# Sharing TensorE's rows between a column product of one batch and a row product of the next

## The edit

`qs` and `ks` are one tile each for both parities: an even batch holds its 48 rows of parts and the 3 rows of maxima in partitions 0 to 63, an odd one in 64 to 127. Each product therefore takes 64 partitions. The column product of batch b and the row product of batch b+1 use different halves, and the program issues them in turn, block by block, where it had issued all columns of a head and then all rows. To let each half be loaded by one DMA, every part is stored to the scratch once for each product that uses it: 12 stores of 128 KB for a batch where there were 6, and 3 DMAs for each half of the heads where there were 7. The room that becomes free goes to an eighth probability buffer, and one memset of `qs` and one of `ks` fall away in the preparation.

```diff
-QRUNS = [(0, 0, 3), (1, 0, 2), (2, 0, 1)]
-KRUNS = [(0, 1, 3), (0, 1, 2), (0, 0, 1)]
-HALF_DMAS = len(QRUNS + KRUNS) + 1
-MROW = 96
+QPARTS = [0, 0, 0, 1, 1, 2]
+KPARTS = [0, 1, 2, 0, 1, 0]
+TERMS = len(QPARTS)
+ROWG = P // 2
+HALF_DMAS = 3
+MROW = TERMS * HD
...
-NPB = 7
-
-PBUF = [0, 1, 2, 3, 4, 5, 6, 0, 1, 2, 3, 4, 5, 6, 2, 3]
-PFREE = {0: -2, 1: -1, 2: 0, 7: 1, 11: 2, 14: 3}
+NPB = 8
...
-        qs = [c.sb(f"qs{i}", [P, H, SEQ], BF16) for i in range(2)]
-        ks = [c.sb(f"ks{i}", [P, H, SEQ], BF16) for i in range(2)]
+        qs, ks = c.sb("qs", [P, H, SEQ], BF16), c.sb("ks", [P, H, SEQ], BF16)
...
+            def store_parts(m, par, which, part):
+
+                sp.wait_ge(s[f"part_{'qk'[which]}"], m * 3 + part + 1)
+                for t, used in enumerate((QPARTS, KPARTS)[which]):
+                    if used == part:
+                        sp.dma_start(scratch[par, which, t].rearrange("d h n -> h d n"),
+                                     qkp[which][:, part]).then_inc(s[f"{'qk'[which]}_written"], 16)
+
             def load_half(m, par, half):
 
                 heads = slice(HH * half, HH * (half + 1))
-                for which, (dst, runs) in enumerate(((qs[par], QRUNS), (ks[par], KRUNS))):
-
-                    sp.wait_ge(s[f"{'qk'[which]}_written"], (m + 1) * 48)
-                    t = 0
-                    for first, stride, count in runs:
...
-                        sp.dma_start(dst[HD * t:HD * (t + count), heads, :], of).then_inc(s[f"half{half}_loaded{par}"], 16)
-                        t += count
+                for which, dst in enumerate((qs, ks)):
+
+                    sp.wait_ge(s[f"{'qk'[which]}_written"], (m + 1) * 16 * TERMS)
+                    of = scratch[par, which, :, :, heads, :].rearrange("t d h n -> (t d) (h n)")
+                    sp.dma_start(dst[ROWG * par:ROWG * par + TERMS * HD, heads, :], of).then_inc(s[f"half{half}_loaded{par}"], 16)
...
-            def rows(n, par, h):
...
-            def cols(b, par, h):
...
+            def products(b, like, h):
+
+                par = like % 2
+                mine, other = slice(ROWG * par, ROWG * (par + 1)), slice(ROWG * (1 - par), ROWG * (2 - par))
+                has_cols, has_rows = 0 <= like < NB, 0 <= like + 1 < NB
+                n = b + 1
...
+                for i in range(3):
+
+                    for x, ((cblk, col, width), (rblk, rcol, rwidth)) in enumerate(zip(COLBANKS[i], ROWBANKS[i])):
+                        if has_cols:
+                            if x == 0 and not (isinstance(b, int) and b == 0 and h == 0):
+                                pe.wait_ge(s["exp_done"], b * (3 * H) + 3 * (h - 1) + i + 1)
+                            nc.tensor.matmul(col_ps[i][:, col:col + width], ks[mine, h, P * cblk:P * (cblk + 1)],
+                                             qs[mine, h, P * cblk:P * cblk + width], start=(x == 0), stop=False,
+                                             skip_group_check=True)
+                        if has_rows:
+                            if x == 0 and not (isinstance(n, int) and n == 0 and h == 0):
+                                pe.wait_ge(s["row_read"], n * (3 * H) + 3 * (h - 1) + i + 1)
+                            ins = nc.tensor.matmul(row_ps[i][:, rcol:rcol + rwidth], qs[other, h, P * rblk:P * (rblk + 1)],
+                                                   ks[other, h, 0:rwidth], start=True, stop=True)
+                            if x == len(ROWBANKS[i]) - 1:
+                                ins.then_inc(s["row_full"], 1)
+                    if has_cols:
+                        for blk, col, width in COLBANKS[i]:
+                            for bias, wide in tables.key_parts(h, width):
+                                ins = nc.tensor.matmul(col_ps[i][:, col:col + wide], identb[:], bias, start=False,
+                                                       stop=True, skip_group_check=True)
+                        ins.then_inc(s["col_full"], 1)
...
                 for h in range(H):
-                    if 0 <= like < NB:
-                        cols(b, par, h)
-                    if 0 <= like + 1 < NB:
-                        rows(b + 1, 1 - par, h)
+                    products(b, like, h)
...
             def probabilities(b, h):
-                if h in PFREE and not (isinstance(b, int) and b * NGRP + PFREE[h] <= 0):
-                    act.wait_ge(s["pv_done"], b * NGRP + PFREE[h])
+                if h % 4 == 0 and not (isinstance(b, int) and b * NGRP + h // 4 - 1 <= 0):
+                    act.wait_ge(s["pv_done"], b * NGRP + h // 4 - 1)
```

More of the change, by code:

```diff
@@ L402, in clear_max, with max_rows @@
+            def max_rows(par, half):
+                return qs[ROWG * par + MROW:ROWG * par + MROW + 3, HH * half:HH * (half + 1), :]
             def clear_max(par, half):
-                sp.dma_start(qs[par][MROW:MROW + 3, HH * half:HH * (half + 1), :], zeros).then_inc(s[f"half{half}_loaded{par}"], 16)
+                sp.dma_start(max_rows(par, half), zeros).then_inc(s[f"half{half}_loaded{par}"], 16)
             def load_max(number, par, half, stored):
                 sp.wait_ge(s["m_stored"], stored)
-                sp.dma_start(qs[par][MROW:MROW + 3, HH * half:HH * (half + 1), :],
+                sp.dma_start(max_rows(par, half),
@@ L434, in step @@
                         for which in range(2):
[L435 to L441, removed]
+                            store_parts(m, par, which, part)
                     if like == -2:
-                        sp.dma_start(zeros, qs[0][0:3, 0:HH, :]).then_inc(s["zeros_stored"], 16)
+                        sp.wait_ge(s["q_set"], 1)
+                        sp.wait_ge(s["k_set"], 1)
+                        sp.dma_start(zeros, qs[0:3, 0:HH, :]).then_inc(s["zeros_stored"], 16)
                         sp.wait_ge(s["zeros_stored"], 16)
@@ L492, in step @@
                         nc.gpsimd.tensor_scalar(bias_qs[:], bias_q[:], scale, None, ALU.mult).then_inc(s["bq_scaled"], 1)
-                        nc.gpsimd.memset(qs[0][:].bitcast(F32), 0.0).then_inc(s["q_set"], 1)
+                        nc.gpsimd.memset(qs[:].bitcast(F32), 0.0).then_inc(s["q_set"], 1)
                     if whole is not None and 1 <= like:
@@ L507, in step @@
                         gather_rows(1, 1, 2)
-                        nc.gpsimd.memset(qs[1][:].bitcast(F32), 0.0).then_inc(s["q_set"], 1)
                         tables.zero_far(pool)
@@ L565, in cols @@
-            def cols(b, par, h):
-                if h % HH == 0:
-                    pe.wait_ge(s["m_loaded"], b * 32 + (h // HH + 1) * 16)
[L570 to L582, removed]
+            def products(b, like, h):
[3 more added lines that the diff above has]
+                n = b + 1
+                if h % HH == 0 and has_cols:
+                    pe.wait_ge(s["m_loaded"], b * 32 + (h // HH + 1) * 16)
+                if h % HH == 0 and has_rows:
+                    pe.wait_ge(s[f"half{h // HH}_loaded{1 - par}"], (n - (1 - par)) * (HALF_DMAS * 8) + HALF_DMAS * 16)
+                for i in range(3):
[19 more added lines that the diff above has]
+                        ins.then_inc(s["col_full"], 1)
@@ L594, in values @@
                         ins = nc.tensor.matmul(out_ps[32 * t:32 * (t + 1), q0:SEQ], vaug[par][:, j, h, :],
-                                               prob[PBUF[h]][:, pcol:pcol + SEQ - q0],
+                                               prob[h % NPB][:, pcol:pcol + SEQ - q0],
                                                start=(j == 0), stop=(j == 3), skip_group_check=True)
@@ L677, in probabilities @@
                     width = sum(x[2] for x in COLBANKS[i])
-                    nc.scalar.activation(prob[PBUF[h]][:, SEQ * i:SEQ * i + width], col_ps[i][:, 0:width],
+                    nc.scalar.activation(prob[h % NPB][:, SEQ * i:SEQ * i + width], col_ps[i][:, 0:width],
                                          ACT.Exp).then_inc(s["exp_done"], 1)
@@ L858, in prepare @@
                     nc.vector.memset(v[:, :, :, HD:HD + 1], 1.0).then_inc(s["v_set"], 1)
-                nc.vector.memset(ks[1][:].bitcast(F32), TWO_ONES).then_inc(s["k_set"], 1)
             def step(b, like, base):
@@ L896, in step @@
                     if like == -2 and h == 0:
-                        nc.vector.memset(ks[0][:].bitcast(F32), TWO_ONES).then_inc(s["k_set"], 1)
+                        nc.vector.memset(ks[:].bitcast(F32), TWO_ONES).then_inc(s["k_set"], 1)
                 if like == -2:
@@ L1654, in hybrid @@
         wsplit = nc.dram_tensor("w_halves", (2 * NE, P, 2, HID), F32, kind="Internal").ap()
-        scratch = nc.dram_tensor("qk_parts", (2, 2, 3, HD, H, SEQ), BF16, kind="Internal").ap()
+        scratch = nc.dram_tensor("qk_parts", (2, 2, TERMS, HD, H, SEQ), BF16, kind="Internal").ap()
         maxima = nc.dram_tensor("maxima", (2, 3 * HH, SEQ), BF16, kind="Internal").ap()
```

## What the kernel has to compute

```python
def attn_a(x, Wq, bq, Wk, bk, Wv, bv, Wo, bo, rel_emb):      # 16 heads of 8 channels, n = 512
    q = (x @ Wq.T + bq).reshape(b, n, 16, 8).transpose(0, 2, 1, 3)
    k, v = ...                                               # likewise
    sim = jnp.einsum('bhid,bhjd->bhij', q, k)
    sim = sim + jnp.transpose(rel_emb[rp_bucket], (2, 0, 1)) * SCALE
    sim = sim + causal                                       # -inf where j > i
    attn = jax.nn.softmax(sim, axis=-1)
    return jnp.einsum('bhij,bhjd->bhid', attn, v).transpose(...).reshape(b, n, d) @ Wo.T + bo

x = x + attn_a(layernorm(x), ...)
x = x + ffn(layernorm(x), ...)       # 8 experts, the best 2 for each token, and a shared one
x = x + attn_b(layernorm(x), ...)    # causal, scaled by 8 ** -0.5, no relative bias
x = x + ffn(layernorm(x), ...)
```

## The kernel as it stood

| | before |
|---|---|
| median of 3 runs | 1640.73 us (1640.0 to 1644.0) |
| the profiled execution | 1637.52 us, span 1635.5 us |
| mean granted TensorE clock | 0.882 |
| PE busy | 1244.3 us (76%), 8806 matmuls |
| DVE busy | 1098.0 us (67%) |
| ACT busy | 832.0 us (51%) |
| DMA | 151.98 MB, mean 93 GB/s |

### Its profile

The page is one execution under the profiler, slowest core; times in us unless marked ns, Lnnn a source line. Parts: engine busy times, 40 slices in busy tenths (PEclk is TensorE's granted clock), DMA queues, the critical chain, the costliest instruction groups (busy, mean ns, idle before and its releaser), DMA issues. The chain is left out here.

```text
span 1635.5 us, 29468 instructions
## 1 busy us (share of the span) xinstructions
PE 1244.3 (76%) x8806; PEld 840.0 (51%) x8806; DVE 1098.0 (67%) x3541; ACT 832.0 (51%) x1646; POOL 563.2 (34%) x658
## 2 busy tenths in 40 slices
PE   1459998999995766998415788899999434999970
PEld 0126665666664655886302444454554333887860
DVE  4657886778725584775467878788873565776772
ACT  1116664666572646775311546666656104776740
POOL 4101221222005525773165421111100445774176
PEclk9869999999996887999755999999999655999985
DMA  4823332433201013889334122212120104889222
GB/s 102 114 56 88 96 99 73 118 94 100 63 3 59 20 52 78 249 242 189 104 75 97 46 58 62 63 43 56 47 43 4 59 20 96 247 243 231 83 74 71
DMA packets 104814, 151.98 MB, mean 93 GB/s; under 512 B 24790, under 2 KB 78614, under 8 KB 101398
## 3 DMA queue, kind: packets, MB, share of 16 engines
q1 hardware_dynamic: 93532, 128.97, 28.7%
q0 software_dynamic: 9984, 20.47, 6.9%
q10 hardware_dynamic: 1152, 0.79, 0.2%
HBM read 108.38 MB, written 41.80 MB: 92 GB/s over the span
## 5 line engine op out<-in xcount | busy, mean ns | idle before, releaser
L787 DVE CUSTOM_DVE_ANT_0 a_row_ps<-a_row_ps,a_rowbias 128x512 f32<-128x512 f32 (+3 forms) x512 | 235.2, 524 | 81.8 <-PE a_row_ps L561 71.2
L787 DVE CUSTOM_DVE_ANT_0 m_row_ps<-m_row_ps,m_rowmask 128x512 f32<-128x512 f32 (+3 forms) x512 | 234.9, 525 | 52.6 <-PE m_row_ps L561 41.2
L678 ACT ACTIVATE a_prob<-a_col_ps 128x512 f32<-128x512 f32 (+1 forms) x384 | 177.5, 528 | 92.1 <-PE a_col_ps L580 89.2
L678 ACT ACTIVATE m_prob<-m_col_ps 128x512 f32<-128x512 f32 (+1 forms) x384 | 174.3, 535 | 75.3 <-PE m_col_ps L580 75.2
L561 PE MATMUL m_row_ps<-m_ks,m_qs 128*128 128x512 bf16 (+3 forms) x512 | 124.2, 326 | 67.1 <-DVE m_rowmax L787 42.3
L575 PE MATMUL a_col_ps<-a_qs,a_ks 128*128 128x512 bf16 (+3 forms) x512 | 134.2, 303 | 20.9 <-DMA a_qs<-maxima 16.3
L561 PE MATMUL a_row_ps<-a_ks,a_qs 128*128 128x512 bf16 (+3 forms) x512 | 112.1, 321 | 45.4 <-DVE a_rowmax L787 23.3
L1547 DVE TENSOR_TENSOR f_hl<-f_hid,f_hh 128x512 fp32r<-128x512 f32 x124 | 88.0, 733 | 71.2 <-ACT f_hh L1360 69.6
L575 PE MATMUL m_col_ps<-m_qs,m_ks 128*128 128x512 bf16 (+3 forms) x512 | 118.6, 308 | 14.0 <-DMA m_qs<-maxima 11.4
L580 PE MATMUL a_col_ps<-a_keyhigh,identb 128*128 128x240 bf16 (+1 forms) x512 | 123.9, 257 | 0.0
L580 PE MATMUL a_col_ps<-a_keylow,identb 128*128 128x240 f16 (+1 forms) x512 | 117.7, 257 | 0.0
(11 more groups left out here) (381 smaller groups left out, 3050.5 us busy)
## 6 DMA issues: line engine op xcount, KB each, us to landing
f_w<-w_halves SPq DMA_DIRECT2D x46, 512.0 KB, 5.1
g_w<-w_halves SPq DMA_DIRECT2D x46, 512.0 KB, 4.8
w_halves<-a_pair SPq DMA_DIRECT2D x18, 512.0 KB, 2.7
qk_parts<-a_qkp SPq DMA_DIRECT2D x48, 128.0 KB, 2.3
qk_parts<-m_qkp SPq DMA_DIRECT2D x48, 128.0 KB, 2.3
y_rows<-f_yrow SPq DMA_DIRECT2D x23, 256.0 KB, 4.8
y_rows<-g_yrow SPq DMA_DIRECT2D x23, 256.0 KB, 4.6
a_pair<-in_whole SPq DMA_DIRECT2D x18, 256.0 KB, 2.7
```

What stands on the lines that cost most here:

```text
L678: nc.scalar.activation(prob[PBUF[h]][:, SEQ * i:SEQ * i + width], col_ps[i][:, 0:width], ACT.Exp).then_inc(s["exp_done"], 1)
L787: ins = nc.vector.tensor_tensor_reduce(row_ps[i][:, col:col + width], row_ps[i][:, col:col + width], bias, 1.0, MASK, ALU.add, ALU.max, ro ...
```

## Timing with the edit

Change in run time: +0.52%.

The kernel after the change takes 1649.36 us (median of 20 runs, 1640.91 to 1657.83) against 1640.74 us of before (20 runs, 1632.33 to 1650.02): a ratio of 1.0052, 95% interval 1.0035 to 1.0068, so half a per cent slower. 1578 us had been forecast.

A forecast was written before the change was run, and what follows sets the result against it. VectorE's 40 to 41 us a batch was to become the limit, with a batch at 44.5 us after in-order waits. Seven steps of each attention save 72 us, less some 10 for incomplete overlap: 1578 us, range 1545 to 1626.

The forecast's parts named there:

- products on two halves of the array's rows overlap: Score products of both attentions: each row product runs beside a column product on the other half of the array.
- the 13.1 us for which row products held TensorE in a step: Attention a: row products hold TensorE 13.1 us a batch, 14.5 in m; the change lets them run beside column products.
- With full overlap TensorE would need about 36 us a batch in a and 29 in m.: Steps with both products: TensorE's need at full overlap, against 51.0 us a batch in a and 48.3 in m before.
- In the steady part of attention a TensorE is the limit: it is busy 48.5 of 50 us: Attention a before the change: TensorE limits at 48.5 of 50 us busy, with VectorE at 40.0 and ScalarE at 31.4.
- The 51.0 us a batch: Attention a before the change: a batch's length, from 314 reads of row scores in 250 us, 64 a batch.
- 44.5 us a batch: Both attentions after the change: estimated batch length, above VectorE's 40 to 41 us because of in-order waits between product streams.
- the sum: Saving over seven steps of each attention: 7 x (51.0 - 44.5) + 7 x (48.3 - 44.5) = 72 us.
- Six more stores a batch ... cost nothing: Scratch stores of each batch: six more fall into a DMA share of 0.36 and cost nothing.
- The way to slower, a loss of clock: TensorE, with gaps in every head, loses clock: 36 us become over 50, kernel near 1665 us; slower given 0.09.

## Review

### Why the prediction was wrong

The change was forecast to save 63 us and the kernel became 8.6 us slower. A step is the work on one batch; in seven of the eight steps of an attention TensorE has column and row products, in the last one column products alone. The main cause of the outcome: the change puts these score products into a 64-row form (a product's form is the part of the array that it takes) but leaves the bias products between them, which add the bias onto each bank of column scores, at 128 rows, and each change of form costs TensorE about 0.10 us, six times a head, 16 heads a step. With the two streams set apart again, in the order of before but still in halves, a step of attention a took 59.0 us against 49.7 before the change: the form costs 9.3 us. With the overlap the step took 49.6: the overlap brings 9.4. So the seven steps of a gained nothing (0.4 us in all), and the last one, which has no row product to overlap, lost 8.9 us. With all score products in one form (half of the bias left out) that last step was 7.4 us shorter again, and the whole kernel took 1622.4 us instead of 1649.4; some of these 27 us may come from a further overlap, of bias with row products, that the one form also allows.

Attention m lost 26.9 us from its first column product on, and there the form explains less. Of the 18.8 us in its steps with both, 9.0 are a standstill of TensorE before the first product of batch 3, which the kernel with only the new order of TensorE and 128-row products has too (8.96 us). Of the 8.1 us in its last step, 4.6 remain at the full clock and 3.5 go with a granted clock of 0.91. Against this stand 18.3 us gained at the starts of the two attentions.

Point by point:

- That products on two halves of the array's rows overlap was right. The trace has a column and a row product of 512 columns start within 0.01 us of each other and both last 0.39 us, and with the products set apart again, still in halves, the kernel took 1753.4 us. But the overlap was sized at the 13.1 us for which row products held TensorE in a step, and measured 9.4, and 0.9 us of that the new order brought alone (49.7 to 48.8 us a step with 128-row products).
- The step that failed: "With full overlap TensorE would need about 36 us a batch in a and 29 in m." It subtracted the row products and added nothing. The cost of leaving and entering the 64-row form was put at nothing without a reason; it is 6 x 16 x 0.10 = 9.6 us a step. No row of the kernel before has bf16 score products of two forms next to each other. What could have warned is the first column product behind the value products, which have the form 128\*32: its weight load stood still at "issue" for 0.20 us before the change already (at 1056.34 us). The Trainium skill, TensorEngine Tiling (Array Packing), Key Properties, says that a change of tiling mode drains TensorE; the trace agrees, with 0.63 us against 0.43 for a bank of 512 columns with its two bias products.
- "In the steady part of attention a TensorE is the limit: it is busy 48.5 of 50 us" was half wrong. The busy time of matmuls overstates how full TensorE is, since a 240-column product is recorded with 0.27 us while the next starts 0.10 us later. VectorE shared the limit: with its reads of the row banks cut to 128 columns, the kernel before took 1590.7 us. The Trainium skill, Perfetto Trace Analysis, Identifying the Most-Contended Engine, says that matmul busy share is not a good measure of how close a kernel is to roofline. The trace agrees: with TensorE 97% busy, the cut on VectorE, which was 80% busy, took 3.3 us off a step of a. The 51.0 us a batch read from 150 to 400 us were high as well; over all seven steps of a it was 49.7.
- 44.5 us a batch was also too low for a kernel without changes of form: in one form a step of a took 46.8 us, and 43.0 with VectorE's reads cut as well, so VectorE holds some 3.8 us of it. That this comes from the single set of row banks, which ties the two engines head by head, is an argument from the program; no run had a second set.
- The step with columns alone was left out of the sum. It had nothing to gain and lost 17 us in the two attentions.
- "Six more stores a batch ... cost nothing" held in the steady steps, 49.6 us with either. It missed the gain at the start of each attention: 11.9 us in a and 6.4 in m in the pair of traces. With the stores and loads of before put back the kernel took 1676.4 us.
- The way to slower, a loss of clock, was named. Clearly lower than before it was in m only: 0.91 over 960 to 1160 us where it had been 0.99, and part of that is the standstill, in which it was granted 0.58. The steps with both in m are 2.6 us longer each, of which the standstill makes up to 1.3. In a it stayed at 0.99 over 150 to 400 us.

The m windows (stretch, length, busy time of PE, PEld, DVE, ACT and POOL, granted clock, DMA share, GB/s), kernel before, then kernel after:

```profile
960.00:1160.00 200.00, 179.13 (x1568) 99.03 (x1560) 163.34 (x687) 125.77 (x269) 22.79 (x32) 0.99 0.23 53
```

```profile
960.00:1160.00 200.00, 180.84 (x1447) 82.65 (x1451) 153.09 (x640) 122.61 (x253) 22.84 (x32) 0.91 0.31 66
```

What stays open is m. What TensorE waits for in the standstill, and what in its new program brings it, isn't shown. The rest of what its seven steps lost goes with the clock: the fifth step, at a clock of 1.00 in both kernels, took 47.1 us before and 46.6 after, and the steps that grew had a lower clock. In one form a step of m still took 50.8 us, with a clock of 0.84 over 960 to 1160 us; with VectorE's reads cut it took 45.8 us with the changes of form and 43.6 without. What lowers the clock wasn't isolated: the kernel with the new order and 128-row products kept 0.97 there, with the standstill in it. Which part of the new stores and loads makes the start faster wasn't tried either, nor was the eighth probability buffer alone.

### What to carry to other kernels

Count the changes of array form in TensorE's order before packing products into parts of the array: here each cost about as much as streaming 240 columns, so a pair has to save more than that or its neighbours have to take the same form. Before taking work off an engine, cut the work of its partner in a kernel of its own: it shows how much room there is below, which busy shares do not. And lay the single steps of two kernels side by side before explaining a mean: half of what the seven steps of m lost stood in one place.

### What the runs showed of the hardware

- A 128-row weight load behind a 64-row bf16 product, or the reverse, doesn't start under it; PEld stood still for 0.20 to 0.23 us, and the net cost was about 0.10 us each way. Between two 64-row products on the same rows it is hidden as between 128-row ones: the bank took 0.44 us in one form, 0.43 before, and 0.63 in two. Where TensorE had waited for ScalarE anyway, in the last step of m, 96 changes cost 4.6 us in place of 8.9.
- The last step of m, with the same products in the same order, took 35.6 us at a granted clock of 1.00 and 39.1 at 0.91.
- In attention m the granted clock over 960 to 1160 us was lower in the kernels with 64-row score products (0.91, and 0.84 in one form) than with 128-row ones in the new order (0.97), although all three have the standstill of 9 us in that stretch and TensorE was busy 180.8, 164.4 and 169.6 of 200 us. The kernel before, without the standstill, had 0.99 at 179.1. In a, over 150 to 400 us, the kernel after kept 0.99.
